# Two PSUM banks instead of one for the attended values of a transformer kernel, and six instead of seven for the rest

## The diff under test

A second bank gathers attended values: even blocks use bank 6, odd blocks bank 7. The ring has banks 0 to 5. The first attend of block n waits for the copy of block n - 2 in place of n - 1, in the program and in the model of `lay_out`, whose plan is made anew with six banks.

```diff
-            GATHERED = 6
-            BANKS = (0, 1, 2, 3, 4, 5, 7)
+            GATHERED = (6, 7)
+            BANKS = (0, 1, 2, 3, 4, 5)
...
                         if (an, at) in ready:
                             since = ready[an, at]
-                            if at == 0 and an:
-                                since = max(since, summed[an - 1])
+                            if at == 0 and an > 1:
+                                since = max(since, summed[an - 2])
...
                     if u == 0:
-                        if n:
-                            eng.wait_ge(self.sums_copied, n)
+                        if n > 1:
+                            eng.wait_ge(self.sums_copied, n - 1)
...
-                        last = eng.matmul(PS[VW * j:VW * (j + 1), self.GATHERED, q0:QB], self.v[par][0:r, t, j, :],
+                        last = eng.matmul(PS[VW * j:VW * (j + 1), self.GATHERED[n % 2], q0:QB], self.v[par][0:r, t, j, :],
...
-                    eng.activation(self.sums[n % 2], PS[:, self.GATHERED, :], ACT.Copy).then_inc(self.sums_copied, 1)
+                    eng.activation(self.sums[n % 2], PS[:, self.GATHERED[n % 2], :], ACT.Copy).then_inc(self.sums_copied, 1)
```

## The computation

```python
x = x + _L0_xattn_ref(_layernorm(x), ctx, ctx, ...)      # 2048 queries x 1601 keys
x = x + _L0_ffn_ref(_layernorm(x), ...)                  # causal attention 2048 x 2048, then 2 of 8 experts
x = x + _L1_xattn_ref(_layernorm(x), ctx, ...)           # 2048 x (1601 + causal 2048)
x = x + _L1_ffn_ref(_layernorm(x), ...)
# each attention, per head:
scores = jnp.einsum('bhqd,bhkd->bhqk', q, k) * scale
weights = jax.nn.softmax(scores, axis=-1)
attn = jnp.einsum('bhqk,bhkd->bhqd', weights, v)
```

## Baseline

| | us |
|---|---|
| three runs | 3058.49 (median), 3047.22, 3058.8 |
| profiled execution, its time | 3057.07 |
| profiled execution, its span | 3055.4 |
| TensorE busy | 2756.5 (90%) |
| VectorE busy | 2016.7 (66%) |
| ScalarE busy | 1690.1 (55%) |
| attend matmuls (L925), x5888 | 750.0 busy |

### One profiled run, no edit

The page is one execution under the profiler, slowest core; times in us unless marked ns, Lnnn a source line. Parts: engine busy times, 40 slices in busy tenths (PEclk is TensorE's granted clock), DMA queues, the critical chain, the costliest instruction groups (busy, mean ns, idle before and its releaser), DMA issues. The chain is left out here.

```text
span 3055.4 us, 84454 instructions
## 1 busy us (share of the span) xinstructions
PE 2756.5 (90%) x36030; PEld 1458.2 (48%) x36031; DVE 2016.7 (66%) x3855; ACT 1690.1 (55%) x3631; POOL 338.8 (11%) x508
## 2 busy tenths in 40 slices
PE   7899999998879999945999937999899999999997
PEld 4345555554434444443666623444544544644454
DVE  4599998963489878341222246999798799795123
ACT  2277777785226667821221121677678777878622
POOL 2200000002510111113000061100000000000000
PEclk9799999999989999967999967899999999999999
DMA  7700210001630330062011149000400400000100
GB/s 242 163 11 15 40 30 23 13 3 49 165 75 10 56 52 14 4 222 82 31 31 31 31 124 205 22 8 8 69 13 8 69 13 8 8 3 2 36 7 21
DMA packets 136119, 153.85 MB, mean 50 GB/s; under 512 B 16144, under 2 KB 115033, under 8 KB 135516
## 3 DMA queue, kind: packets, MB, share of 16 engines
q1 hardware_dynamic: 132700, 140.39, 18.7%
q0 software_dynamic: 3072, 8.39, 0.8%
HBM read 95.91 MB, written 52.24 MB: 48 GB/s over the span
## 5 line engine op out<-in xcount | busy, mean ns | idle before, releaser
L987 DVE TENSOR_REDUCE arena<-PS 128x1 f32<-128x512 f32 (+5 forms) x2976 | 1661.6, 628 | 165.3 <-PE PS L868 158.2
L960 ACT ACTIVATE arena<-PS 128x512 f32<-128x512 f32 (+4 forms) x2944 | 1426.9, 617 | 505.3 <-PE PS L868 493.9
L868 PE MATMUL PS<-arena 99*32 99x512 bf16 (+11 forms) x25216 | 1472.7, 360 | 76.5 <-issue 22.2
L868 PEld LDWEIGHTS PS<-arena 96*32 96x32 bf16 (+2 forms) x25216 | 722.5, 97 | 984.0 <-DVE arena L987 251.3
L925 PE MATMUL PS<-arena 128*32 128x512 f32 (+4 forms) x5888 | 750.0, 571 | 7.9 <-issue 5.6
L925 PEld LDWEIGHTS PS<-arena 128*32 128x32 f32 (+1 forms) x5888 | 195.5, 111 | 79.6 <-issue 5.3
L1470 ACT ACTIVATE arena<-PS 128x352 f32<-128x352 f32 x78 | 36.2, 463 | 329.9 <-PE PS L1413 329.9
L1413 PE MATMUL PS<-arena 128*128 x624 | 203.0, 469 | 2.5 <-DVE arena L1600 2.5
L1608 DVE TENSOR_TENSOR arena<-PS,arena 128x352 f32<-128x352 f32 x78 | 40.9, 524 | 200.9 <-ACT arena L1470 200.9
L1074 POOL TENSOR_SCALAR_AFFINE_SELECT arena<-arena 128x512 f32<-128x512 f32 x128 | 81.0, 635 | 693.8 <-ACT arena L960 693.1
L1413 PEld LDWEIGHTS PS<-arena 128*128 128x128 f32 x624 | 113.4, 192 | 65.8 <-issue 16.6
(11 more groups left out here) (140 smaller groups left out, 1461.2 us busy)
## 6 DMA issues: line engine op xcount, KB each, us to landing
arena<-q_parts SPq DMA_DIRECT2D x288, 64.0 KB, 2.4
arena<-k_parts_own SPq DMA_DIRECT2D x48, 256.0 KB, 9.7
arena<-k_parts_ctx SPq DMA_DIRECT2D x48, 200.1 KB, 9.4
q_parts<-arena SPq DMA_DIRECT2D x24, 384.0 KB, 4.4
v_own<-arena SPq DMA_DIRECT2D x32, 256.0 KB, 3.0
arena<-v_own SPq DMA_DIRECT2D x8, 1024.0 KB
v_ctx<-arena SPq DMA_DIRECT2D x24, 256.0 KB, 3.2
arena<-v_ctx SPq DMA_DIRECT2D x8, 768.0 KB
```

The lines of the kernel that those rows point to most:

```text
L868: last = eng.matmul(dst[r:end], lhs[:, r:end], rhs, start=start, stop=stop)
L960: eng.activation(self.probs[count % self.DEEP][0:r, j, q0:QB], PS[0:r, bank, q0:QB], ACT.Exp, scale=SCALE).then_inc(self.probs_ready, 1)
L987: eng.tensor_reduce(self.peaks[n % 2][:, G * s + j:G * s + j + heads, c], PS[:, bank, 0:self.width(self.pieces[n % NB][k])].rearrange("p ( ...
```

## Measured

The edit cost 0.89% of the run time.

The changed kernel takes 3082.35 us (median of four runs, 3079.5 to 3085.01) against 3057.43 us before: a ratio of 1.0089, with a 95% interval of 1.0065 to 1.0113. It is slower by 24.9 us.

A forecast was written before the change was run, and what follows sets the result against it. The prediction took the attentions to be bound by TensorE and its two consumers sharing the PSUM ring, with no slack. From 3058 us it added 38 for the lost bank and subtracted 8 saved: 3088 us, range 3035 to 3150.

The forecast's parts named there:

- two factors of the sum: In the attentions' ring cost: bank waits growing by a sixth, and a little over half of that counting as time.
- nothing has slack in the attentions: Three attention stages: TensorE busy 99 to 100 us and VectorE 97 to 98 us of each 100 us shown.
- TensorE waits for the ring: Between 2000 and 2800 us, weight loads wait 91.3 us for VectorE and 73.7 us for ScalarE to free banks.
- the waits for a bank grow by a sixth: Attention ring waits of 165 us grow 27 us in 800 us, or 67 us over some 1950 us of attention.
- a little over half of that growth counts: Weight-load waits in attention are partly hidden under running matmuls, so 38 us of 67 us counts, an estimate.
- the 38 us that the sum put down for the bank: Attentions: the time added by losing one of seven ring banks, 38 us.
- The 8 us that the second gathering bank and a freer order were to save: Attentions: first attends no longer wait for the copy, 2.7 us, plus some 5 us for freer placing; about 8 us.
- the part of the planner, to which it gave 5 us: Order of steps in the attentions: the planner is freer to place attends, allowed some 5 us of saving.
- The way to a time that is not slower: Attentions: short hidden waits, six banks enough, freer order; then 3040 us. Chances: faster by over 0.5% 0.20, within 0.5% 0.20.
- the waits are short and hidden under running matmuls: TensorE's present ring waits: 0.28 us on average over 584, hidden under running matmuls.
- six banks still cover one attend: Ring in the attentions: six banks still supply the consumers during one attend burst of eight matmuls.
- a freer order removes ScalarE's 36.3 us of waiting for a block's last attend: ScalarE at the copy of attended values: the freer order removes its stalls, 36.3 us of waiting for the last attend.

## Review

### Why the prediction was right, and where its terms were not

The main cause first: the kernel became slower because the ring of PSUM banks between TensorE and its two readers lost one of its seven banks. With that cut alone, one gathering bank as before and the eighth bank unused, the kernel took 3087.56 us against 3053.04 for the kernel before measured beside it, as slow as with the whole change (3082.35 against 3057.43). With the same order of steps and one bank more it took 3046.33 us; with one bank fewer again (five) 3188.88.

The direction was forecast rightly and by the right mechanism. That the size came out too (3088 us; measured 3082.35) is in part luck, for two factors of the sum were far off and made up for each other. Point by point:

- That nothing has slack in the attentions and that TensorE waits for the ring: this held. The attentions grew by 22.9 us (2044.7 to 2067.6), the span by 22.4. In a steady stretch with the same steps, TensorE fills six banks behind an attend and must then wait for ScalarE to free one (twice, 0.22 and 0.23 us), where with seven it fills all nine without a stop; a cycle from one attend to the next is 2.68 us in place of 2.58. On gaps that come back in every cycle, the Trainium skill ("Perfetto Trace Analysis", Optimization Strategy) says that they can mean too little SBUF or PSUM for the next tile; here the trace agrees, with those two waits.
- That the waits for a bank grow by a sixth was mis-sized. Over the three attentions TensorE waited 457.1 us for VectorE or ScalarE to free a ring bank before and 668.2 us after: 211 us more, nearly half as much again, not a sixth (67 us). Part of this may be a change of label, for its waits for nothing that the trace shows fell by 91 us (264.1 to 172.8).
- That a little over half of that growth counts was mis-sized the other way: the attentions grew by 22.9 us, about a ninth of the 211. Such waiting can lie under matmuls still running: in the steady stretch a weight load waits 0.31 us for a bank while the attend ahead of it, 1.03 us long, is still at work. The two errors cancelled: the 38 us that the sum put down for the bank lie near what it cost (34.5 us with the order made anew, 41.2 with the order held), but not by its factors. The better scale is the readers: ScalarE's idle time ahead of its exponentials rose by 19.0 us (505.3 to 524.3), VectorE's ahead of its maxima by 12.3 (165.3 to 177.6).
- The 8 us that the second gathering bank and a freer order were to save do not show in the attentions. The first attends' wait for the copy (2.7 us) went, but the transposes of the copy waited 25.4 us in place of 18.8. With six ring banks the attentions took 2064.8 us with one gathering bank and 2067.6 with two. The times (3087.56 and 3082.35 us) leave room for some 5 us, and the overlapping intervals of the two ratios (1.0085 to 1.0133 and 1.0065 to 1.0113) do not settle that.
- What the prediction missed is the part of the planner, to which it gave 5 us. With the old order kept on six banks and two gathering banks the kernel took 3152.37 us, 3.2% above the kernel before; the order made anew held the loss to 0.9%. The causal second attention lost almost nothing (456.8 to 457.7 us), because an order made for six banks is the better one there: on seven banks such an order took 445.8 us.
- The way to a time that is not slower was that the waits are short and hidden under running matmuls, that six banks still cover one attend, and that a freer order removes ScalarE's 36.3 us of waiting for a block's last attend. The first held for much of the waiting, since the time rose by only a ninth of what the waits did. The second did not hold: in the steady stretch TensorE stopped twice after the sixth fill behind an attend. Nor did the third: the 36.3 us became 33.9.

The Trainium skill ("Perfetto Trace Analysis", Matmul Optimizations) asks for all eight PSUM banks to be used. That is not enough to choose here: eight are in use before and after, at 3057.43 and 3082.35 us, and the kernel with six ring banks that left one bank unused, at 3087.56, did much as the changed one. What counted here is in which role a bank stands.

What stays open is whether the attend, in which no bank is filled, is what makes the ring need its depth. With most attends in two halves and one ring step between them, six banks still lost 22.9 us against seven (3080.11 and 3057.25). But the halves made ScalarE wait in another way: 306.5 of the 502.4 us that it sat idle ahead of its exponentials, with seven banks, ended with an attend whose second half freed a buffer, where before the change 493.9 of 505.3 us ended with a score. So this comparison does not settle the question.

### What to carry to other kernels

Before a second buffer is bought with a shared one, look up what waits for each: here 2.7 us of waiting went to the one and 457.1 us to the other. Do not turn a wait of weight loads into time by a fixed share: with six banks and the attends in halves, TensorE waited 416.4 us for ring banks in place of 668.2, and the time was the same (3080.11 and 3082.35 us). Look at the idle time of the readers, and compare a repeating cycle at equal order. Where a planner lays the steps, hold its order when the cost of a resource is to be measured, for it hides part of it (0.9% in place of 3.2% here).

### What had not been expected

- The loss is far from even per bank: with the plan made anew each time, 34.5 us for the seventh bank and 101.3 us for the sixth.
- The order laid out for six banks, run on seven, is a little faster than the order laid out for seven: 3046.33 us, a ratio of 0.9971 (0.9954 to 0.9987). In the profiled executions the second attention gained most (456.8 to 445.8 us). The reason stays open.
- Cutting most attends in halves nearly doubles the attend matmuls (5888 to 10496 on the profile page) and leaves the time where it was (a ratio of 1.0006).
